# Second layer of the experts computed transposed, with stationary weights, in a gated cross-attention block with experts

## The chip, the cores and the metric

One core of one Trainium2 chip. The metric is the device time of one execution in microseconds, the median of several runs. Below, TensorE is PE in the profile's rows (PEld its weight loads), DVE is VectorE, ACT ScalarE, POOL GpSimd and SP SyncE.

## What is computed

A cross-attention block, then a mixture of experts, each added to its input with a gain tanh(g). The change touches the experts alone. With 16 batches of 112 tokens of width 256 there are 1792 tokens; each of 8 experts takes the 448 tokens that score highest for it:

```python
xt = x.reshape(n, h)                       # n = 1792, h = 256
S = sigmoid(xt @ Wg).T
G, I = top_k(S, k)                         # k = 448 for each of 8 experts
ex = xt[I]
hid = gelu(einsum('ekh,ehf->ekf', ex, W1) + b1[:, None, :])     # f = 1024
out = (einsum('ekf,efh->ekh', hid, W2) + b2[:, None, :]) * G[..., None]
new_x = zeros_like(xt).at[I.reshape(-1)].add(out.reshape(-1, h))
```

## The kernel before

It is written engine by engine, each with its own instruction stream and semaphores between them. Names: P = 128, S = 112 tokens in a tile, D = 256, E = 8 experts, KD = D/P = 2, KF = 1024/P = 8, CAP = 448 rows of an expert, ST = CAP/S = 4 tiles. The first stage (to about 500 us) is the attention over 16 batches; then comes the choice of tokens, mostly on DVE (to about 536 us), and then the expert stage.

Every product of the expert layers is done three times, since each fp32 operand is split into a high part and a low part (fp32r): `products` (L402 and on, L407 in the rows) issues high x high, high x low and low x high. For each expert:

- POOL gathers its 448 token rows from DRAM (`gather`, L628), four indirect DMAs of 112 rows. PE transposes them (`transpose_ex`, L2148) into two banks, ACT takes the high part (`high_ex`, L1087), DVE the low one (`lows_ex`, L1681).
- `expert_in` on PE: for each of 8 slices f of the hidden width, 2 x 3 products with 128 x 128 of W1 stationary and all 448 rows moving, into one half of bankS. ACT does Gelu with b1 (`hidden`, L1094), DVE splits the result into `hidT` high (L1689) and low (L1691): `split_hidden`. So the hidden rows stand transposed, with the hidden width on the partitions.
- `expert_out` on PE: for each of 4 tiles of 112 rows, 8 x 3 products with 128 x 112 of `hidT` stationary and 256 columns of W2 moving. Tiles 0 and 1 go into bankK, 2 and 3 into bankV (`bankY`). Between the halves `find(e + 2)` (L2138) finds the rows of the expert after the next, by 16 small products with one-hot rows (`hot`, L1661).
- `results` on DVE for each half: one add of b2 out of PSUM over two tiles (L1724) and two multiplies by the gate (L1729). POOL then adds two tiles to the output by indirect DMA (`scatter`, L644). One waits for the scatters of the expert before.
- The weights of the next expert are loaded by SP (`load_expert`, L491, L493), one raw buffer for each layer; ACT takes their high parts (`highs`, L1078, L1081) after its Gelus, DVE the low ones (`low_w1`, L1668; `low_w2`, L1674). b2 of all experts is broadcast to 112 partitions by one DMA of 896 KB before the expert stage; b1 is loaded as rows and transposed once.

The order of the work is written out by hand: on each engine `expert(e, ...)` is one step, experts 2 to 5 run in a hardware loop of two steps, the first and the last two are written out. On DVE a step is: the 8 splits, the tokens' low parts, the one-hot rows, w1's low part, the first half's results, the row numbers (`ids`, L1700 to L1706), w2's low part, the second half's results, the gates of the expert after next (`gates`, L1713, L1715).

Of the kernel before, what the change touches and what calls it, by code (L numbers as in the profile page):

```python
# [50 lines left out]
def flamingo_block_kernel(  # L51
# [93 lines left out]
    with ExitStack() as stack:  # L145
# [26 lines left out]
        b1_rows = sb("b1_rows", [E * KF, P])  # L172
        b1T = sb("b1T", [P, E * KF])
# [101 lines left out]
        b2_all = sb("b2_all", [S, E, D])  # L275
# [17 lines left out]
        y_b = sb("y_b", [S, ST, D])  # L293
# [10 lines left out]
        bankX = (bankP, bankT[0])  # L304

# [11 lines left out]
        b2_in = sem("b2_in")  # L317
        ex_in = [sem("ex_in0"), sem("ex_in1")]
        y_out = [sem("y_out0"), sem("y_out1")]

# [4 lines left out]
        def settle(eng):  # L325


            eng.sem_inc(waited, 1)
# [47 lines left out]
        y_full, y_free, y_done = sem("y_full"), sem("y_free"), sem("y_done")  # L376
        v_exp, gate_sum = sem("v_exp"), sem("gate_sum")

        N_SMALL = 6
# [32 lines left out]
        def _(sp):  # L412
# [39 lines left out]
            sp.dma_start(b1_rows[:, :], b1.rearrange("e (k p) -> (e k) p", p=P)).then_inc(small_in, 16)  # L452
# [33 lines left out]
            sp.dma_start(b2_all[:, :, :], b2.partition_broadcast(S)).then_inc(b2_in, 16)  # L486
# [13 lines left out]
        def _(pool):  # L500
# [132 lines left out]
            def scatter(e, par, n):  # L633
# [51 lines left out]
            scatter(2 * n + 1, 1, n)  # L685
# [5 lines left out]
        def _(act):  # L691
# [382 lines left out]
            def highs(e, par):  # L1074

                wait_for(act, w1_in, 16 * (e + 1))
                wait_for(act, h_full, KF * (e - 1))
                nc.scalar.activation(w1[par][:, 0, :, :].rearrange("p k n -> p (k n)"), raw1[:, :], ACT.Copy).then_inc(w1_high, 1)  # L1078
                wait_for(act, w2_in, 16 * (e + 1))
                wait_for(act, y_full, 2 * (e - 1))  # L1080
                nc.scalar.activation(w2[par][:, 0, :, :].rearrange("p k n -> p (k n)"), raw2[:, :], ACT.Copy).then_inc(w2_high, 1)  # L1081

# [6 lines left out]
            def hidden(e):  # L1089
                for f in range(KF):  # L1090
# [4 lines left out]
                                         bias=b1T[:, bass.ds(e * KF + f, 1)]).then_inc(h_free, 1)  # L1095

            act.wait_ge(b1_full, 1)
            nc.scalar.activation(b1T[:, :], bankT[1][:, 0:E * KF], ACT.Copy).then_inc(b1_done, 1)
# [3 lines left out]
            high_ex(1)  # L1102
            highs(1, 1)
            with act.Fori(0, E // 2 - 1) as n:
                for par in range(2):
                    hidden(2 * n + 1 + par)
                    high_ex(2 * n + 2 + par)
                    highs(2 * n + 2 + par, par)
# [4 lines left out]
        def _(dve):  # L1113
# [570 lines left out]
            def split_hidden(e):  # L1684
                for f in range(KF):
# [540 lines left out]
```

## Time and profile before

| | us |
|---|---|
| median of 3 runs | 735.4 (735.32 to 735.56) |
| the profiled execution's own time | 735.01 |
| its span | 733.2 |
| busy: PE / DVE / ACT / POOL | 668.1 / 578.3 / 492.1 / 345.7 |

The profile is of one execution. Its span leaves out 1.8 us of the time, which lie before the first and behind the last instruction. Times in a row are from the start of the span. A record of PE reaches from an instruction's start to its modelled end and overlaps the next one's, so what a run of products costs is read from the start of one group to the start of the next.

### The profile page before, as it was taken

Reading aid. Unit: us, or ns where it says so; the run is one execution under the profiler, and the core shown is the slowest. Engines: PE = TensorE matmul, PEld = TensorE weight load, DVE = VectorE, ACT = ScalarE, POOL = GpSimd, SP = SyncE. Lnnn points to the kernel's source line nnn. Section 1 sums busy time; section 2 is a strip of 40 time slices with the busy share of each in tenths; the row PEclk is TensorE's granted clock in tenths of the full one; section 3 lists DMA queues with packets and bytes.
Section 4 is the critical chain, followed back from the end, with each engine's and each line's share of the span. In section 5 each row is a group of like instructions: output and inputs, shape, how many; then the busy total and the mean of one; then the engine's idle time right before and its main releaser. Section 6 shows DMA issues by size and latency. Waiting matters only on the chain.

```text
span 733.2 us, 16445 instructions
## 1 busy us (share of the span) xinstructions
PE 668.1 (91%) x5015; PEld 559.3 (76%) x5015; DVE 578.3 (79%) x1577; ACT 492.1 (67%) x1004; POOL 345.7 (47%) x382
## 2 busy tenths in 40 slices
PE   6899999999999999999999999831599999999992
PEld 6667877877877878778778777720489999999992
DVE  7878888888888888888888877468678898888851
ACT  2679888988989989989889899830033454243520
POOL 1644564554654654645646544330043446644433
PEclk8999999999999999999999999965599999999996
DMA  7310050110110101101100000041014446654422
GB/s 209 104 35 1 29 162 14 36 43 16 33 31 27 33 20 39 33 19 33 40 13 6 19 13 8 14 152 46 0 51 140 91 105 162 158 148 105 86 26 25
DMA packets 29863, 42.61 MB, mean 58 GB/s; under 512 B 3472, under 2 KB 23760, under 8 KB 29712
## 3 DMA queue, kind: packets, MB, share of 16 engines
q1 hardware_dynamic: 24192, 34.78, 15.6%
q0 software_dynamic: 5632, 7.34, 6.3%
q8 instruction: 20, 0.33, 0.2%
q14 instruction: 19, 0.16, 0.1%
HBM read 34.78 MB, written 7.34 MB: 57 GB/s over the span
## 4 chain that ended last, share of the span: by engine, by line
PE 84%; DVE 7%; issue 3%; POOL 1%; DMA 1%; ACT 1%; SPq 0%; DVEq 0%; POOLq 0%; ACTq 0%
PE bankK L407 22%; PE bankV L407 21%; PE bankS L407 10%; PE bankO L1895 7%; PE bankP L1879 7%; PE bankS L1869 7%; PE bankT L1845 4%; DVE hit L1596 2%; PE bankT L1800 2%; PE bankT L1854 1%; DMA lat_w<-in_L_xattn_ln_l_b_dram 1%; PE bankO L2138 1%; DVE cand L1604 1%; PE bankT L1927 1%; PE bankP L2148 0%
## 5 line engine op out<-in xcount | busy, mean ns | idle before, releaser
L520 POOL TENSOR_TENSOR rnorm<-ss_max,minus_half 122x8 f32<-122x8 f32 (+1 forms) x80 | 134.9, 1686 | 6.7
L1094 ACT ACTIVATE hid<-bankS,b1T 128x448 f32<-128x448 f32 x64 | 40.7, 636 | 96.7 <-PE bankS L407 95.1
L407 PE MATMUL bankV<-even 128*122 128x512 f32 x384 | 105.2, 410 | 0.0
L407 PE MATMUL bankK<-even 128*122 128x512 f32 x366 | 99.5, 407 | 1.1 <-DVE even L1292 0.7
L1225 DVE CUSTOM_DVE_ANT_0 prob<-bankS,nm 112x488 f32<-112x488 f32 x128 | 82.4, 662 | 18.1 <-PE bankS L1869 15.6
L628 POOL DMA_INDIRECT ex<-tokens_scratch,idx x32 | 42.6, 1332 | 107.5 <-issue 81.0
L764 ACT ACTIVATE prob<-prob,least 112x488 f32<-112x488 f32 x128 | 90.2, 707 | 1.1 <-DVE least L1225 0.9
L518 POOL TENSOR_SCALAR ss_max<-ss 122x8 f32<-122x8 f32 (+1 forms) x80 | 27.8, 347 | 133.8 <-DVE ss L1190 133.7
L771 ACT ACTIVATE prob<-prob,rden 112x488 f32<-112x488 f32 x128 | 84.1, 705 | 0.0
L407 PEld LDWEIGHTS bankK<-even 128*122 128x122 f32 x366 | 63.5, 184 | 22.5 <-issue 6.2
L778 ACT ACTIVATE pT<-bankP 122x448 f32<-122x448 f32 x128 | 69.4, 542 | 15.4 <-PE bankP L1879 13.3
L1190 DVE TENSOR_REDUCE ss<-sq 122x8 f32<-122x512 f32 (+1 forms) x80 | 54.8, 685 | 30.1 <-ACT sq L727 28.1
L407 PEld LDWEIGHTS bankV<-even 128*122 128x122 f32 x384 | 66.6, 186 | 13.1
L1879 PE MATMUL bankP<-ident,prob 112*122 112x112 f32 x512 | 71.7, 262 | 1.6 <-ACT pT L778 1.6
L1879 PEld LDWEIGHTS bankP<-ident,prob 112*122 112x122 f32 x512 | 56.3, 140 | 16.0 <-issue 9.0
L644 POOL DMA_INDIRECT out_dram<-y,idx_y x32 | 50.5, 1578 | 32.4 <-DVE y L1729 23.9
L1869 PE MATMUL bankS<-kT,qT 64*112 64x488 f32 x384 | 58.8, 410 | 0.0
L727 ACT ACTIVATE sq<-bankK 122x512 f32<-122x512 f32 (+1 forms) x76 | 45.5, 599 | 17.7 <-PE bankK L407 17.7
L1895 PE MATMUL bankO<-pT,V 122*64 122x112 f32 x1024 | 56.1, 262 | 0.7 <-ACT pT L778 0.7
L1895 PEld LDWEIGHTS bankO<-pT,V 122*64 122x64 f32 x1024 | 49.3, 137 | 8.7 <-issue 5.5
L735 ACT ACTIVATE kraw<-bankK 122x512 f32<-122x512 f32 (+1 forms) x76 | 45.8, 602 | 0.0
L1208 DVE TENSOR_TENSOR kn<-kraw,rnorm 122x512 f32<-122x512 f32 x64 | 43.8, 684 | 1.5 <-POOL rnorm L520 1.3
(229 smaller groups left out, 1451.8 us busy)
## 6 DMA issues: line engine op xcount, KB each, us to landing
raw<-in_L_ffn_W_dram SPq DMA_DIRECT2D x16, 1024.0 KB, 5.8
ctx_in<-in_ctx_dram SPq DMA_DIRECT2D x16, 375.0 KB
x_in<-in_x_dram SPq DMA_DIRECT2D x16, 112.0 KB
x_res<-in_x_dram SPq DMA_DIRECT2D x16, 112.0 KB, 2.1
out_dram<-x SPq DMA_DIRECT2D x16, 112.0 KB, 1.9
tokens_scratch<-x SPq DMA_DIRECT2D x16, 112.0 KB, 1.9
raw<-in_L_xattn_Wkv_dram SPq DMA_DIRECT2D x2, 512.0 KB, 8.6
b_all<-in_L_ffn_b_dram SPq DMA_DIRECT2D x1, 896.0 KB, 5.3
```

The lines of the kernel that those rows point to most:

```text
L407: mm = nc.tensor.matmul(out, lhs(a), rhs(b), start=first and n == 0, stop=last and n == 2)
L520: nc.gpsimd.tensor_tensor(rnorm[0:rows, m, :], ss_max[0:rows, m, :], minus_half[0:rows, 0:H], ALU.pow).then_inc(rn_done, 1)
L644: nc.gpsimd.indirect_dma_start(out_rows[:, :], bass.IndirectOffsetOnAxis(ap=idx_y[:, par, t:t + 1], axis=0), y[:, par, t, :], None, bounds ...
L735: nc.scalar.activation(kraw[0:rows, m % 2, :], k_bank(slot, m)[0:rows, 0:INNER], ACT.Copy).then_inc(k_free, 1)
L764: nc.scalar.activation(prob[:, h % 4, :], prob[:, h % 4, :], ACT.Exp, bias=least[:, h:h + 1], scale=-1.0, accum_out=den[:, par, h:h + 1]). ...
L771: nc.scalar.activation(prob[:, h % 4, :], prob[:, h % 4, :], ACT.Copy, scale=rden[:, h:h + 1]).then_inc(scaled, 1)
L778: nc.scalar.activation(pT[0:KR, h, :, :], bankP[0:KR, 0:KT * S].rearrange("p (t s) -> p t s", t=KT), ACT.Copy).then_inc(p_free, 1)
L1190: nc.vector.tensor_reduce(ss[0:rows, m, :], sq[0:rows, m % 2, :].rearrange("p (h d) -> p h d", h=H), AX.X, ALU.add).then_inc(ss_done, 1)
L1225: nc.vector.tensor_tensor_reduce(prob[:, h % 4, :], bankS[0:S, h % 2, 0:KP], nm[:, par, :], 1.0, MIN_START, ALU.add, ALU.min, least[:, h:h ...
L1869: last = nc.tensor.matmul(bankS[0:S, side, 0:KP], qT[rows, par, a, pair, :], kT[rows, par, k, pair, :], start=(n == 0), stop=(n == 2), til ...
L1879: last = nc.tensor.transpose(bankP[0:KR, t * S:(t + 1) * S], prob[:, h % 4, t * KR:(t + 1) * KR], ident[0:S, 0:S])
L1895: last = nc.tensor.matmul(bankO[rows, pair * S:(pair + 1) * S], V[0:KR, par, t, h * DH:(h + 1) * DH], pT[0:KR, h, t, :], start=(t == 0), s ...
```

## The change

For experts 0 to 6 the second layer is turned round: 128 x 128 of W2 is stationary and all 448 rows of `hidT` move, 24 products into bankK for the first 128 output columns and 24 into bankV for the others. ACT copies each bank to SBUF as `yT`, with b2 added as a bias of each partition (`copy_y`), PE transposes each half back, four transposes into bankT (`back`), and DVE multiplies 4 x 128 columns out of PSUM by the gates (`results`). b2 is therefore loaded as rows beside b1 and transposed with it. The first half's transposes stand in the middle of the second half's products, the second half's after two slices of the next expert's first layer; on DVE the second half's `results` and `gates` come after the next expert's first split. An expert's four scatters all follow its second half.

The last expert keeps the old form of products (`expert_out_rows`), but each tile has a bank of its own, one DVE instruction (multiply by the gate, add the gated b2) and one scatter as soon as the tile is there.

```diff
-b1_rows = sb("b1_rows", [E * KF, P])
-b1T = sb("b1T", [P, E * KF])
+b_rows = sb("b_rows", [E * (KF + KD), P])
+bT = sb("bT", [P, E * (KF + KD)])
...
-y_b = sb("y_b", [S, ST, D])
+yT = sb("yT", [P, KD, CAP])
+b2_last = sb("b2_last", [S, D])
+b2_gated = sb("b2_gated", [S, ST, D])
...
+bank_last = (bankK[:, :], bankV[:, :], bankS[:, 0, :], bankS[:, 1, :])
...
-    sp.dma_start(b1_rows[:, :], b1.rearrange("e (k p) -> (e k) p", p=P)).then_inc(small_in, 16)
+    sp.dma_start(b_rows[0:E * KF, :], b1.rearrange("e (k p) -> (e k) p", p=P)).then_inc(small_in, 16)
+    sp.dma_start(b_rows[E * KF:E * (KF + KD), :], b2.rearrange("e (k p) -> (e k) p", p=P)).then_inc(small_in, 16)
...
-    sp.dma_start(b2_all[:, :, :], b2.partition_broadcast(S)).then_inc(b2_in, 16)
+
+    sp.dma_start(b2_last[:, :], b2[E - 1:E, :].partition_broadcast(S)).then_inc(b2_in, 16)
...
-            if t % 2 == 0:
-                wait_for(pool, y_done, 2 * e + t // 2 + 1)
+            if each:
+                wait_for(pool, y_done, KD * e + t + 1)
+                settle(pool)
+            elif t == 0:
+                wait_for(pool, y_done, KD * e + KD)
                 settle(pool)
...
+    scatter(2 * n + 1, 1, n, each=True)
...
+    def copy_y(e, c):
+
+        wait_for(act, y_full, KD * e + c + 1)
+        wait_for(act, back_full, KD * (e - 1) + c + 1)
+        nc.scalar.activation(yT[:, c, :], bankY[c][:, 0:CAP], ACT.Identity,
+                             bias=bT[:, bass.ds(E * KF + KD * e + c, 1)]).then_inc(y_copied, 1)
+
+    def after_hidden(e, par):
+
+        high_ex(e + 1)
+        high1(e + 1, 1 - par)
+        copy_y(e, 0)
+        high2(e + 1, 1 - par)
+        copy_y(e, 1)
...
-    def results(e, par, half):
+    def results(e, par, c):
 
         wait_for(dve, gate_sum, 3 * e + 3)
-        tiles = range(2 * half, 2 * half + 2)
-        wait_for(dve, y_full, 2 * e + half + 1)
-
-        wait_for(dve, y_done, 2 * (e - 1) + half + 1)
-        nc.vector.tensor_tensor(y_b[:, tiles[0]:tiles[-1] + 1, :],
-                                bankY[half][0:S, 0:2 * D].rearrange("s (t d) -> s t d", t=2),
-                                b2_all[:, bass.ds(e, 1), :].to_broadcast([S, 2, D]), ALU.add).then_inc(y_free, 1)
-        wait_for(dve, y_free, 2 * e + half + 1)
-        for t in tiles:
-            last = nc.vector.tensor_scalar(y[:, par, t, :], y_b[:, t, :], gate_v[:, par, t:t + 1], None, ALU.mult)
-        last.then_inc(y_done, 1)
-
-    def expert(e, par, n, more=2):
-
-        split_hidden(e)
+        wait_for(dve, back_full, KD * e + c + 1)
+        nc.vector.tensor_tensor(y[:, par, :, c * P:(c + 1) * P], bankT[1][0:S, 0:ST * P].rearrange("s (t d) -> s t d", t=ST),
+                                gate_v[:, par, :].unsqueeze(2).to_broadcast([S, ST, P]), ALU.mult).then_inc(y_done, 1)
+
+    def gate_bias(e, par):
+
+        dve.wait_ge(b2_in, 16)
+        wait_for(dve, gate_sum, 3 * e + 3)
+        settle(dve)
+        for t in range(ST):
+            last = nc.vector.tensor_scalar(b2_gated[:, t, :], b2_last[:, :], gate_v[:, par, t:t + 1], None, ALU.mult)
+        last.then_inc(bias_done, 1)
+        dve.wait_ge(bias_done, 1)
+
+    def result_rows(e, par, t):
+
+        wait_for(dve, y_full, KD * e + t + 1)
+        settle(dve)
+        nc.vector.scalar_tensor_tensor(out=y[:, par, t, :], in0=bank_last[t][0:S, 0:D], scalar=gate_v[:, par, t:t + 1],
+                                       in1=b2_gated[:, t, :], op0=ALU.mult, op1=ALU.add).then_inc(y_done, 1)
...
+    def expert(e, par, n, more=2, first=False):
+
+        split_hidden(e, 0)
+        if not first:
+            results(e - 1, 1 - par, 1)
+            if more:
+                gates(e + 1, 1 - par)
+        for f in range(1, KF):
+            split_hidden(e, f)
...
-        results(e, par, 0)
         if more > 1:
             ids(e + 2, par, n + 1)
         if more:
+            results(e, par, 0)
             low_w2(e + 1, 1 - par)
-        results(e, par, 1)
-        if more > 1:
-            gates(e + 2, par)
...
+    gate_bias(E - 1, 1)
+    for t in range(ST):
+        result_rows(E - 1, 1, t)
...
+    def back(e, c):
+
+        wait_for(pe, y_copied, KD * e + c + 1)
+        wait_for(pe, y_done, KD * e + c)
+        for t in range(ST):
+            last = nc.tensor.transpose(bankT[1][0:S, t * P:(t + 1) * P], yT[:, c, t * S:(t + 1) * S], ident[:, :])
+        last.then_inc(back_full, 1)
...
             last.then_inc(h_full, 1)
+            if f == 1 and not first:
+                back(e - 1, 1)
+
+    def expert_out_rows(e, par):
+
+        wait_for(pe, w2_low, e + 1)
+        for t in range(ST):
+            if t < 2:
+                wait_for(pe, y_copied, KD * (e - 1) + t + 1)
+            for f in range(KF):
+                if t == 0:
+                    wait_for(pe, hid_done, KF * e + f + 1)
+                last = products(bank_last[t][0:S, 0:D], lambda a: hidT[:, a, f, t * S:(t + 1) * S],
+                                lambda a: w2[par][:, a, f, :], f == 0, f == KF - 1)
+            last.then_inc(y_full, 1)
 
     def expert_out(e, par, n, more):
         wait_for(pe, w2_low, e + 1)
-        for half in range(2):
-            if half and more > 1:
+        for c in range(KD):
+            if c and more > 1:
                 find(e + 2)
-            wait_for(pe, y_free, 2 * (e - 1) + half + 1)
-            for t in range(2):
-                rows = (2 * half + t) * S
-                for f in range(KF):
-                    if half == 0 and t == 0:
-                        wait_for(pe, hid_done, KF * e + f + 1)
-                    last = products(bankY[half][0:S, t * D:(t + 1) * D], lambda a: hidT[:, a, f, rows:rows + S],
-                                    lambda a: w2[par][:, a, f, :], f == 0, f == KF - 1)
+            wait_for(pe, y_copied, KD * (e - 1) + c + 1)
+            for f in range(KF):
+                if c == 0:
+                    wait_for(pe, hid_done, KF * e + f + 1)
+                if c and f == KF // 2:
+                    back(e, 0)
+                last = products(bankY[c][:, 0:CAP], lambda a: w2[par][:, a, f, c * P:(c + 1) * P],
+                                lambda a: hidT[:, a, f, :], f == 0, f == KF - 1)
             last.then_inc(y_full, 1)
...
             transpose_ex(e + 1, 1 - par, n + par)
-        expert_out(e, par, n, more)
+        if more:
+            expert_out(e, par, n, more)
+        else:
+            expert_out_rows(e, par)
```

On PE, the end of expert 1 before (written out, the same as in the loop but for register instructions); bankO's rows are `find`:

```order
L407 MATMUL bankK<-odd,hidT 112x256 [waits hid_done]
L407 MATMUL bankK<-odd,hidT 112x256 x2
L407 MATMUL bankK<-odd,hidT 112x256 [waits hid_done]
L407 MATMUL bankK<-odd,hidT 112x256 x26
L2138 MATMUL bankO<-carry_e,onehot 112x20 [waits hot_done,gate_sum,carry_done]
L2138 MATMUL bankO<-carry_e,onehot 112x20 x7
L2138 MATMUL bankO<-carry_e,onehot 112x20 [waits hot_done]
L2138 MATMUL bankO<-carry_e,onehot 112x20 x7
L407 MATMUL bankV<-odd,hidT 112x256 [waits y_free]
L407 MATMUL bankV<-odd,hidT 112x256 x47
```

and now, from the end of bankK's products on:

```order
L410 MATMUL bankK<-hidT,odd 128x448 [waits hid_done]
L410 MATMUL bankK<-hidT,odd 128x448 x2
L2175 MATMUL bankO<-carry_e,onehot 112x20 [waits hot_done,gate_sum,carry_done]
L2175 MATMUL bankO<-carry_e,onehot 112x20 x7
L2175 MATMUL bankO<-carry_e,onehot 112x20 [waits hot_done]
L2175 MATMUL bankO<-carry_e,onehot 112x20 x7
L410 MATMUL bankV<-hidT,odd 128x448 [waits y_copied]
L410 MATMUL bankV<-hidT,odd 128x448 x11
L2194 MATMUL bankT<-ident,yT 112x128 [waits y_done,y_copied]
L2194 MATMUL bankT<-ident,yT 112x128 x3
L410 MATMUL bankV<-hidT,odd 128x448 x12
```

The 96 products of 256 columns are 48 of 448, the wait for `y_free` is one for `y_copied`, and four transposes that wait for ACT's copy stand within bankV's products.

On PE, the start of expert 1 now; before, its products into bankS followed one another with nothing between:

```order
L410 MATMUL bankS<-exT,odd 128x448 [waits h_free]
L410 MATMUL bankS<-exT,odd 128x448 x5
L2194 MATMUL bankT<-ident,yT 112x128 [waits y_done,y_copied]
L2194 MATMUL bankT<-ident,yT 112x128 x3
L410 MATMUL bankS<-exT,odd 128x448 [waits h_free]
```

Four transposes of expert 0's second half stand between its second and third slice.

On DVE, from w2's low part in expert 0 to the second split of expert 1, before (L1724 and L1729 are `results`, L1713 and L1715 `gates`):

```order
L1674 TENSOR_TENSOR odd<-raw,odd 128x2048 [waits w2_high]
L1724 TENSOR_TENSOR y_b<-bankV,b_all 112x512 [waits y_full,gate_sum]
L1729 TENSOR_SCALAR y<-y_b,gate_v 112x256 [waits y_free]
L1729 TENSOR_SCALAR y<-y_b,gate_v 112x256
L1713 TENSOR_TENSOR gate_v<-bankO,gate_s 112x4 [waits y_done,v_exp]
L1715 TENSOR_SCALAR gate_v<-gate_v,tanhs 112x4 [waits gate_sum]
L1689 CAST hidT<-hid 128x448 [waits y_full,h_free]
L1691 TENSOR_TENSOR hidT<-hid,hidT 128x448 [waits hid_high]
L1689 CAST hidT<-hid 128x448 [waits y_full,h_free]
L1691 TENSOR_TENSOR hidT<-hid,hidT 128x448 [waits hid_high]
```

and now, from the last of the row numbers' instructions (L1744 is `results`, L1736 and L1738 `gates`, L1712 and L1714 a split):

```order
L1729 TENSOR_TENSOR gate_s<-bankO,gate_s 112x4 [waits gate_sum]
L1744 TENSOR_TENSOR y<-bankT,gate_v 112x4x128 [waits back_full,gate_sum]
L1697 TENSOR_TENSOR odd<-raw,odd 128x2048 [waits w2_high]
L1712 CAST hidT<-hid 128x448 [waits y_full,h_free]
L1714 TENSOR_TENSOR hidT<-hid,hidT 128x448 [waits hid_high]
L1744 TENSOR_TENSOR y<-bankT,gate_v 112x4x128 [waits back_full,gate_sum]
L1736 TENSOR_TENSOR gate_v<-bankO,gate_s 112x4 [waits y_done,v_exp]
L1738 TENSOR_SCALAR gate_v<-gate_v,tanhs 112x4 [waits gate_sum]
L1712 CAST hidT<-hid 128x448 [waits y_full,h_free]
L1714 TENSOR_TENSOR hidT<-hid,hidT 128x448 [waits hid_high]
```

Each half's three instructions became one; the second half's and the gates moved behind the first split, and wait there for the transposes.

## Rows read from the trace of the kernel before

**Rows 1.** The page: shares of the span by engine, and the chain that ended last.

```profile
PE 668.1 (91%) x5015; PEld 559.3 (76%) x5015; DVE 578.3 (79%) x1577; ACT 492.1 (67%) x1004; POOL 345.7 (47%) x382
...
PE 84%; DVE 7%; issue 3%; POOL 1%; DMA 1%; ACT 1%; SPq 0%; DVEq 0%; POOLq 0%; ACTq 0%
```

**Rows 2.** Expert stage: length, busy PE, PEld, DVE, ACT, POOL, clock, DMA share, GB/s.

```profile
580.00:600.00 20.00, 20.00 (x143) 19.22 (x142) 16.35 (x35) 8.40 (x12) 11.59 (x8) 1.00 0.62 152
```

**Rows 3.** TensorE in order of time, expert 2: start us, us, what.

```profile
586.05 9.87 PE L407 MATMUL bankS<-exT,even 128*128 128x448 f32 x48
595.76 0.55 PE L2148 MATMUL bankP<-ident,ex 112*128 112x112 f32 x4
596.15 0.55 PE L2148 MATMUL bankT<-ident,ex 112*128 112x112 f32 x4
596.46 5.92 PE L407 MATMUL bankK<-even,hidT 128*112 128x256 f32 x48
602.22 0.95 PE L2138 MATMUL bankO<-carry_e,onehot 112*112 x16
603.02 5.82 PE L407 MATMUL bankV<-even,hidT 128*112 128x256 f32 x48
608.68 9.90 PE L407 MATMUL bankS<-exT,odd 128*128 128x448 f32 x48
```

**Rows 4.** All engines in order of time, the end of the program.

```profile
713.95 5.87 PE L407 MATMUL bankV<-odd,hidT 128*112 128x256 f32 x48
...
719.91 0.69 DVE L1724 TENSOR_TENSOR y_b<-bankV,b_all 112x512 f32<-112x512 f32 x1 [4.36 <-issue]
720.64 0.62 DVE L1729 TENSOR_SCALAR y<-y_b,gate_v 112x256 f32<-112x256 f32 x2
722.13 1.45 POOL L644 DMA_INDIRECT out_dram<-y,idx_y  x1 [2.50 <-DVE y L1729]
723.89 1.45 POOL L644 DMA_INDIRECT out_dram<-y,idx_y  x1 [0.30 <-issue]
```

**Rows 5.** The output tensor in the last stretch: from issue to landing.

```profile
DMA to landing us min/median/max: 3.5/3.6/4.7
```

**Rows 6.** TensorE in order of time, first layer of expert 1.

```profile
563.15 10.06 PE L407 MATMUL bankS<-exT,odd 128*128 128x448 f32 x48
```

**Rows 7.** TensorE in order of time, transposes of the first stage.

```profile
315.62 0.54 PE L1800 MATMUL bankT<-ident,z 125*128 125x125 f32 x3
316.00 0.26 PE L1801 MATMUL bankT<-ident,z 112*128 112x112 f32 x1
316.10 0.54 PE L1879 MATMUL bankP<-ident,prob 112*122 112x112 f32 x4
```

**Rows 8.** ACT, DVE and POOL in order of time beside expert 3.

```profile
610.61 0.23 DVE L1715 TENSOR_SCALAR gate_v<-gate_v,tanhs 112x4 f32<-112x4 f32 x1
...
611.41 0.64 ACT L1094 ACTIVATE hid<-bankS,b1T 128x448 f32<-128x448 f32 x1 [0.51 <-PE bankS L407]
...
612.08 0.39 DVE L1689 CAST hidT<-hid 128x448 fp32r<-128x448 f32 x1
...
612.50 0.62 DVE L1691 TENSOR_TENSOR hidT<-hid,hidT 128x448 fp32r<-128x448 f32 x1
...
619.66 0.55 ACT L1087 ACTIVATE exT<-bankT 128x448 fp32r<-128x448 f32 x1
...
620.08 1.93 ACT L1078 ACTIVATE even<-raw 128x2048 fp32r<-128x2048 f32 x1
...
621.41 2.08 DVE L1661 TENSOR_TENSOR onehot<-slot_ids,row_no 112x896 bf16<-112x896 bf16 x2
...
628.35 2.33 POOL L628 DMA_INDIRECT ex<-tokens_scratch,idx  x1 [8.93 <-issue]
```

**Rows 9.** The tile bankT in the expert stage: duration of one in ns, min/median/max.

```profile
L2148 PE MATMUL bankT<-ident,ex x32: 259/259/259, 537.8 to 687.2; 112*128 112x112 f32 x32
```

**Rows 10.** Groups by form in the expert stage: busy us, mean ns, idle before.

```profile
L407 PE MATMUL bankS<-exT,odd 128*128 128x448 f32 x192 | 39.7, 366 | 0.0
```

More of the change, by code:

```diff
@@ L375, in flamingo_block_kernel @@
         first_sent = sem("first_sent")
-        y_full, y_free, y_done = sem("y_full"), sem("y_free"), sem("y_done")
+        y_full, y_copied, back_full, y_done = sem("y_full"), sem("y_copied"), sem("back_full"), sem("y_done")
         v_exp, gate_sum = sem("v_exp"), sem("gate_sum")
-        N_SMALL = 6
+        bias_done = sem("bias_done")
+        N_SMALL = 7
         block = stack.enter_context(nc.Block())
@@ L631, in gather, with scatter @@
                         bounds_check=TOK - 1).then_inc(ex_in[par], 16)
-            def scatter(e, par, n):
+            def scatter(e, par, n, each=False):
                 if par:
@@ L1094, in hidden @@
                     nc.scalar.activation(hid[:, f % 2, :], bankS[:, f % 2, 0:CAP], ACT.Gelu,
-                                         bias=b1T[:, bass.ds(e * KF + f, 1)]).then_inc(h_free, 1)
+                                         bias=bT[:, bass.ds(e * KF + f, 1)]).then_inc(h_free, 1)
             act.wait_ge(b1_full, 1)
-            nc.scalar.activation(b1T[:, :], bankT[1][:, 0:E * KF], ACT.Copy).then_inc(b1_done, 1)
+            nc.scalar.activation(bT[:, :], bankT[1][:, 0:E * (KF + KD)], ACT.Copy).then_inc(b1_done, 1)
             act.wait_ge(b1_done, 1)
@@ L1101, in _ @@
             hidden(0)
-            high_ex(1)
-            highs(1, 1)
+            after_hidden(0, 0)
             with act.Fori(0, E // 2 - 1) as n:
@@ L1760, in _ @@
             hot(1)
-            dve.wait_ge(b2_in, 16)
             lows_ex(0)
@@ L1766, in _ @@
             for par in range(2):
-                expert(par, par, 0)
+                expert(par, par, 0, first=par == 0)
             with dve.Fori(1, E // 2 - 1) as n:
@@ L2126, in _ @@
             nc.tensor.matmul(bankS[0:S, 0, 0:P], ones_b[:, :], before_c[:, :], start=False, stop=True).then_inc(place_full, 1)
-            nc.tensor.transpose(bankT[1][:, 0:E * KF], b1_rows[:, :], ident[0:E * KF, 0:E * KF]).then_inc(b1_full, 1)
+            nc.tensor.transpose(bankT[1][:, 0:E * (KF + KD)], b_rows[:, :], ident[0:E * (KF + KD), 0:E * (KF + KD)]).then_inc(b1_full, 1)
             def find(e):
@@ L2150, in transpose_ex, with expert_in @@
                     last.then_inc(ext_full, 1)
-            def expert_in(e, par, n):
+            def back(e, c):
[4 more added lines that the diff above has]
+                last.then_inc(back_full, 1)
+            def expert_in(e, par, n, first):
                 wait_for(pe, w1_low, e + 1)
@@ L2181, in _, with expert @@
             find(1)
-            def expert(e, par, n, more=2):
-                expert_in(e, par, n)
+            def expert(e, par, n, more=2, first=False):
+                expert_in(e, par, n, first)
                 if more:
                     transpose_ex(e + 1, 1 - par, n + par)
-                expert_out(e, par, n, more)
+                if more:
+                    expert_out(e, par, n, more)
+                else:
+                    expert_out_rows(e, par)
             for par in range(2):
-                expert(par, par, 0)
+                expert(par, par, 0, first=par == 0)
             with pe.Fori(1, E // 2 - 1) as n:
```

27 lines of the change are left out of this document (12 added, 15 removed).

## The prediction

> **What bounds the kernel now.** I read the page's shares, clock row and chain first. TensorE is busy for 91% of the span, and the chain that ended last runs through it for 84% [rows 1]. In a stretch of 20 us of the expert stage TensorE is busy 20.00 us at a granted clock of 1.00 (the 2.4 GHz level), DVE 16.35 us, ACT 8.40, POOL 11.59 [rows 2]. So an expert costs what its TensorE instructions cost, and another engine matters only if its new order makes TensorE wait.
>
> One expert in order of time on TensorE [rows 3]: first layer, 48 products of 448 columns, from 586.05 to 595.76, 9.71 us, 0.2023 us apart; 8 transposes of the next expert's tokens to 596.46, 0.70 us; 48 products of 256 columns into bankK to 602.22, 5.76 us; the 16 small products that find the rows, 0.80 us; 48 of 256 columns into bankV to 608.68, 5.66 us. Together 22.63 us. The second layer is 11.42 us of it, 0.119 us a product. A product of 448 columns does 1.75 times the columns for 1.70 times the time, so column for column the two forms cost nearly the same; what the change saves is that 96 x 256 = 24,576 columns become 48 x 448 = 21,504, since rows of 112 no longer leave 16 of 128 output partitions unused.
>
> After the last product (its record ends at 713.95 + 5.87 = 719.82) come one add of b2 over two tiles (0.69), two multiplies (0.62), 0.87 us from DVE's end to POOL's start, and two scatters that start at 722.13 and 723.89 [rows 4]. The span ends at 733.2, 9.3 us after the last one's start; that a scatter lands 3.6 us after its issue [rows 5] is the first part of this, and the change touches none of it.
>
> **The change, part by part.**
>
> *Second layer, 7 of 8 experts.* Removed: 96 products, 11.42 us. Added: 48 products of 448 columns. Their form (128 stationary columns, 448 moving, same type) is that of the first layer, so 9.71 us. Net -1.71 us an expert, -12.0 us for seven. An upper bound is the slowest first layer, that of expert 1, whose record is 10.06 us [rows 6] where the one above has 9.87 [rows 3]: 9.90 us a run, and -10.6 us. The Trainium skill, "TensorE: Matmul & The Clock Gate", section "Back-to-back issue gap", has a stream of pairs of load and product run at about 131 ns a product for 512 columns and 81 for 128; by it, as an estimate between the two, 448 columns would take 123 ns and 256 take 94, so that this term would be about -22 us; the rows here, 202 and 119 ns, do not agree, and the sum goes by them.
>
> *Transposes back.* Added on TensorE: 2 groups of 4 for each of the seven experts, 14 groups. The trace of before has no transpose of 128 moving columns. From below: the token transposes, 112 columns, four from 595.76 to 596.15 and the eight in 0.70 [rows 3], so 0.35 a group. From above, of pipelined ones: three of 125 columns and one of 112 in the first stage take 315.62 to 316.10, 0.48, of which the three 0.38 [rows 7]. I take 0.40 a group: +5.6 us, with 4.9 and 6.7 as ends. For the far end, not pipelined at all, see the third rival.
>
> *The groups' waits.* The first group (after half of the second product run) waits for ACT's copy of bankK. The copy is like ACT's copy of 448 columns from PSUM, 0.55 us [rows 8]. In front of it in ACT's queue stand the high parts of the tokens and of w1; in the trace w1's is over at 620.08 + 1.93 = 622.0 [rows 8], in an expert whose bankK products start at 608.68 + 9.71 + 0.70 = 619.1 [rows 3] and end 5.76 later, at 624.9; they will end 0.9 earlier, so ACT is ready all the same. TensorE then has 0.80 + 12 x 0.202 = 3.2 us of work before it needs the copy. The second group stands after two of the next expert's eight steps, 2.4 us after bankV's end, and ACT by then has done the high part of w2 (as large as w1's, 1.93 [rows 8]), begun 6 us before. Both waits cost nothing; if ACT came late by more than 2 us, TensorE would wait for the excess.
>
> *DVE.* Per expert two adds and four multiplies (2 x 1.31 [rows 4]) go and two multiplies over 512 elements out of PSUM come; the nearest is the add out of PSUM, 0.69. DVE gets 1.2 us lighter. But one of the two now stands, with the two small gate instructions (0.23 the second, no more the first; 0.4 together), between the first and the second split of the hidden rows. Relative to the expert's start: TensorE ends step 2 at 2.43, the group at 2.83, the multiply runs to about 3.6, the gates to 4.1; the second split could have begun at 3.1 (2.43 and a Gelu of 0.64 [rows 8]) and is 1.0 late. A split pair takes 1.05 us (612.08 to 612.50 + 0.62 = 613.12 [rows 8]) against 1.21 of a TensorE step, so DVE gains 0.15 a step, and the group's 0.40 of TensorE time gives slack too. The Gelu of step 4 needs the second split done: 5.2 against 5.24 for its products; and TensorE needs that Gelu only a step later, 0.55 us of slack. Costed at nothing; the cover is that slack. Finding the rows waits for the one-hot rows of the expert after next, ended at 621.41 + 2.08 = 623.5 [rows 8]; bankK's products will end at 619.1 + 24 x 0.202 = 624.0. The margin shrinks from 1.4 to 0.5 us and holds. The multiply of the first half then waits for its group, about 1 us of idle DVE, and w2's low part behind it is needed 10 us later.
>
> *Scatters.* All four of an expert now follow its second half, about 4.7 us into the next expert. They are about 1.8 us apart (1.76 in [rows 4]) and over by 12 us; POOL's next gather began 628.35 - 608.68 = 19.7 us into its expert [rows 3, 8]. For the last pair: those of expert 6 start 4.7 us in, the last at 10.0, and land by 13.6; the first of expert 7 is ready at 10.1 + 2.8 + 0.05 + 0.4 + 0.87 = 14.3. The wait between them costs nothing, by 0.7 us, and a loss there would be caught up, as tiles come 2.8 us apart and scatters 1.75.
>
> *Last expert.* Its products are unchanged. After the last product: one multiply-add of 256 elements (between 0.31, half of the two multiplies' 0.62, and 0.69, the add of 512 elements; I take 0.42, nearer the multiply, which has as many elements), the same 0.87, one scatter. Its start falls 0.09 + 0.42 + 0.87 = 1.4 us after the last product, where the last one's was 723.89 - 719.82 = 4.1: -2.7 us (-2.4 to -2.8).
>
> *Nothing:* one more small DMA and 16 more rows in b1's transpose and copy, long before they are needed; b2's large load goes, which nobody waited for in the trace.
>
> **Sum.** -12.0 + 5.6 - 2.7 = -9.1 us against the profiled execution's 735.0: 725.9. That execution lies 0.4 below the median of the runs, 735.4; from the median it is 726.3. With all ends: -12.0 + 4.9 - 2.8 = -9.9 (725.5) and -10.6 + 6.7 - 2.4 = -6.3 (729.1).
>
> **Rivals.**
>
> 1. *DVE's new order stalls the first layer.* If the slack is not there, each of seven experts pays the 1.0 us less the group's 0.4, 0.6 x 7 = 4.2 us: 730.5. For it: margins of 0.04 and 0.5 us are small beside semaphore delays I didn't count. Against: two slacks in series, and DVE is idle for 3 us of 20 [rows 2]. 10%.
>
> 2. *The tail does not shorten*, because the last scatter finds its predecessors still in flight or expert 6's scatters land late. Only -6.4: 729.0. Against: a pair 1.76 us apart was taken before, and its second landed as any other [rows 4, 5]. 7%.
>
> 3. *The transposes back do not pipeline, and it ends slower.* A transpose's own record is 259 ns [rows 9], a product's 366 [rows 10] against 202 between starts. If a group inside an accumulating run is drained before and after, it costs 4 x 0.26 + 0.16 = 1.2 us, 14 of them 16.9: -12.0 + 16.9 - 2.7 = +2.2, 737.6. The sign turns at (12.0 + 2.7) / 14 = 1.05 us a group. Against: every group of four in the trace, between products too, took 0.31 to 0.48 [rows 3, 7]. The Trainium skill, "TensorE: Matmul & The Clock Gate", section "Part 4: PE-mode transpose", speaks against this change: it gives about 275 ns for a transpose inside a kernel; 56 of them would be 15.4 us and the sum +0.7, 736.1. Here the record agrees with that figure as a latency, but the starts lie 78 to 127 ns apart [rows 3, 7]. 6%, half of it slower by over 0.2%, half around no change.
>
> **The numbers.** 77% for the forecast. About 0.2%, 1.5 us, is what a measurement of this kernel can tell from no change. The range 724.8 to 730.0 holds the forecast with its ends, 0.7 us beyond the low one, the second rival and the milder half of the first. Faster by over 0.2%: forecast, rivals 1 and 2, 94%; within 3%; slower 3%.
>
> **What would show it.** Right: an expert's period of about 21.7 us (22.63 - 1.71 + 0.80); bankK and bankV products 0.202 us apart; groups of four transposes in about 0.40 with no idle on TensorE before them; the last scatter's start 1.4 us after the last product. Wrong: idle before the first layer's products put down to ACT (rival 1), TensorE groups near 1.2 us (rival 3), or the end more than 9.4 us after the last scatter's start (rival 2).

## The result, and the profile after

The changed kernel takes 727.9 us (median of 4 runs, 725.9 to 730.8), the kernel before 735.5 (4 runs). The ratio is 0.990, 95% interval 0.9877 to 0.9923: faster by 7.6 us and inside the range, where the sum had 9.1. The profiled execution took 727.47 us, its span is 725.7 against 733.2 (-7.5).

TensorE in order of time over expert 2, from its first product to expert 3's:

```profile
583.74 2.59 PE L410 MATMUL bankS<-exT,even 128*128 128x448 f32 x12
586.16 0.60 PE L2194 MATMUL bankT<-ident,yT 128*112 128x128 f32 x4
586.52 7.62 PE L410 MATMUL bankS<-exT,even 128*128 128x448 f32 x36
593.99 0.55 PE L2185 MATMUL bankP<-ident,ex 112*128 112x112 f32 x4
594.37 0.55 PE L2185 MATMUL bankT<-ident,ex 112*128 112x112 f32 x4
594.69 5.10 PE L410 MATMUL bankK<-hidT,even 128*128 128x448 f32 x24
599.62 1.01 PE L2175 MATMUL bankO<-carry_e,onehot 112*112 x16
600.49 2.68 PE L410 MATMUL bankV<-hidT,even 128*128 128x448 f32 x12
603.01 0.60 PE L2194 MATMUL bankT<-ident,yT 128*112 128x128 f32 x4
603.36 2.68 PE L410 MATMUL bankV<-hidT,even 128*128 128x448 f32 x12
605.88 2.59 PE L410 MATMUL bankS<-exT,odd 128*128 128x448 f32 x12
```

These answer to [rows 3]. The period is 22.14 us where it was 22.63; I had said 21.7. No row carries an idle time: TensorE is still the bound. The products into bankK start 4.93 us before the next group, those into bankV 2.52 + 2.52, together 9.97 where I had 9.71. Each group of four transposes occupies 0.35 or 0.36 between its own start and the next product's.

The end, in order of time, answering to [rows 4]:

```profile
708.89 5.88 PE L410 MATMUL bankS<-odd,hidT 128*112 128x256 f32 x48
714.93 0.48 DVE L1761 SCALAR_TENSOR_TENSOR y<-bankS,gate_v,b_gated 112x256 f32<-112x256 f32 x1 [2.38 <-PE bankS L410]
716.29 1.45 POOL L652 DMA_INDIRECT out_dram<-y,idx_y  x1 [1.41 <-DVE y L1761]
```

The last scatter starts 716.29 - 714.77 = 1.5 us after TensorE's last record ends, where it was 4.1.

From the two traces the 7.5 us split thus: the expert stage on TensorE, from expert 0's first product to the end of the last, 179.8 us before (540.03 to 719.82) and 175.1 now (539.70 to 714.77), -4.7; from there to the end 13.4 and 10.9, -2.5; everything ahead of the stage -0.3, which lies within the spread of that part between executions (last section) and is not the change's doing as far as is shown.

### The profile page after: what moved, and what is told of

It is laid out like the page before. It is cut to its first block, busy times and chain, and to the rows that moved or that the text cites. A ratio compares the mean times of both kernels' runs of the same rounds, so it can differ in the third digit from the quotient of the medians.

```text
span 725.7 us, 15902 instructions
## 1 busy us (share of the span) xinstructions
PE 664.2 (92%) x4735; PEld 549.0 (76%) x4735; DVE 569.3 (78%) x1551; ACT 501.2 (69%) x1018; POOL 349.9 (48%) x382
## 4 chain that ended last, share of the span: by engine, by line
PE 85%; DVE 7%; issue 2%; ACT 1%; DMA 1%; POOL 1%; SPq 0%; POOLq 0%; DVEq 0%; ACTq 0%
PE bankK L410 21%; PE bankV L410 20%; PE bankS L410 11%; PE bankO L1932 7%; PE bankP L1916 7%; PE bankS L1906 7%; PE bankT L1882 4%; DVE hit L1619 2%; PE bankT L1837 2%; PE bankT L1891 1%; DMA lat_w<-in_L_xattn_ln_l_b_dram 1%; PE bankO L2175 1%; PE bankT L2194 1%; DVE cand L1627 1%; PE bankT L1964 1%
## 5 line engine op out<-in xcount | busy, mean ns | idle before, releaser
L633 POOL DMA_INDIRECT ex<-tokens_scratch,idx x32 | 48.1, 1504 | 96.3 <-issue 73.0
L1119 ACT ACTIVATE hid<-bankS,bT 128x448 f32<-128x448 f32 x64 | 40.7, 636 | 41.0 <-PE bankS L410 34.0
L652 POOL DMA_INDIRECT out_dram<-y,idx_y x32 | 48.9, 1529 | 32.3 <-DVE y L1744 15.5
```

The source lines that it names most:

```text
L633: nc.gpsimd.indirect_dma_start(ex[:, par, t, :], None, tokens[:, :], bass.IndirectOffsetOnAxis(ap=idx[:, par, t:t + 1], axis=0), bounds_ch ...
L652: nc.gpsimd.indirect_dma_start(out_rows[:, :], bass.IndirectOffsetOnAxis(ap=idx_y[:, par, t:t + 1], axis=0), y[:, par, t, :], None, bounds ...
```

## The experiments

The runs of one kernel spread by some 2 us to either side (the kernel before, 26 runs on one chip: 732.8 to 737.4), so what is worth less is read from the profiled executions: the stage from expert 0's first product to expert 7's, seven periods. The stage is 158.5 us before, 153.5 in the changed kernel and 153.4 in a second execution of that (e9 below), and 158.5 in e2, whose seven experts are those of before.

**The two parts apart.** e1 gives the changed kernel the old end of the last expert; two tiles share a bank again, `result_pair` adds b2 over the two and multiplies each by its gate, and the scatters wait for a pair. Of the diff, the part on DVE:

```diff
-    for t in range(ST):
-        result_rows(E - 1, 1, t)
+    for half in range(2):
+        result_pair(E - 1, 1, half)
```

> The changed kernel, but the last expert ends as before the change: two tiles to a bank, one add of b2 and two multiplies for each pair, the scatters after each pair. Theory A (the gain is the sum of two separate parts, shorter TensorE work in seven experts and 2.4 us less after the last product): 2.4 us longer than the changed kernel in the span (728.1 against 725.7), all of it between TensorE's last product and the last scatter's start (4.1 us instead of 1.5). Rival B (the new end is short only because the scatters of the expert before moved, or the last pair's would have been caught up anyway): less than 1 us longer.

e2 gives the kernel before the new end alone (`expert_out_rows`, `gate_bias`, `result_rows`, `each=True`).

> The kernel before, with the new end of the last expert alone (a bank, one multiply-add and one scatter for each tile). Theory A: 2.4 us less than before, span 730.8, TensorE's time in the experts unchanged (period 22.6 to 22.7 us), last scatter 1.5 us after the last product. Rival B: no change beyond 0.5 us, since it needs the turned layer. Neither: if the four separate scatters collide with each other, slower.

In e1 the old end shows again, and the stage is 153.5 us:

```profile
709.85 5.88 PE L410 MATMUL bankV<-odd,hidT 128*112 128x256 f32 x48
715.83 0.69 DVE L1763 TENSOR_TENSOR b_gated<-bankV,b_last 112x512 f32<-112x512 f32 x1 [4.34 <-PE bankV L410]
716.56 0.61 DVE L1768 TENSOR_SCALAR y<-b_gated,gate_v 112x256 f32<-112x256 f32 x2
718.06 1.45 POOL L653 DMA_INDIRECT out_dram<-y,idx_y  x1 [2.17 <-DVE y L1768]
719.82 1.45 POOL L653 DMA_INDIRECT out_dram<-y,idx_y  x1 [0.30 <-issue]
```

719.82 - 715.73 = 4.1 us. From the stage's start to the end of the span e1 takes 188.5 us, the changed kernel 186.0: +2.5. e2's stage is 158.5 us as before, and from its start to the end it takes 190.5 where the kernel before takes 193.2: -2.7. So e1 is 4.7 us shorter than before in this stretch and e2 2.7, together 7.4 where the changed kernel is 7.2 shorter: in the profiled executions the parts are separate and add up, and rival B falls. The medians agree in sign but are smaller: e1 0.996 of before (0.9938 to 0.9982), 2.3 us, e2 0.9974 (0.9957 to 0.9990), 2.1 us. Only the profiled executions can be taken apart; of e1's runs the slower ones show a lower mean granted clock (733.3 to 733.8 us at 0.948 and 0.949, 728.5 at 0.956), which the last section comes back to.

**What a transpose back costs.** e3 issues each group twice, e4 issues one of the four.

```diff
-    for t in range(ST):
+    for t in list(range(ST)) * 2:
```

and for e4, which leaves three of four tiles untransposed and whose DVE multiply reads the one block for all four:

```diff
-    for t in range(ST):
-        last = nc.tensor.transpose(bankT[1][0:S, t * P:(t + 1) * P], yT[:, c, t * S:(t + 1) * S], ident[:, :])
+    last = nc.tensor.transpose(bankT[1][0:S, 0:P], yT[:, c, 0:S], ident[:, :])
```

> The changed kernel with each group of transposes back issued twice (same source, same bank; the result is the same). Theory A (TensorE is the bound without gaps, and the shortfall of 1.6 us against the prediction is mostly that a group costs 0.44 us, since the product behind it is recorded as starting 0.03 us after the last transpose and then lasts 0.29 us instead of 0.20): 14 more groups at 0.44, +6.2 us, span 731.9; the period 22.0 becomes 22.9. Rival C (a group costs the 0.355 us that lie between its first start and the next product's, the shortfall is waits for ACT and DVE, which further work on TensorE would hide): +5.0 us or less. Rival D (groups inside a run drain the array, 1.2 us each): far more than +6.

> The changed kernel with one transpose instead of four in each group; three of four tiles are not transposed, and DVE multiplies the one tile's block four times, the same 512 elements. Theory A: 42 transposes fewer at 0.109 to 0.111 us, -4.6 us, span 721.1, period 21.4. Rival C: what is left of waits for ACT's copy and for DVE shows, -3.7 us or less, with idle before the products that follow.

TensorE in order of time at the start of expert 4, in e3:

```profile
629.72 2.59 PE L410 MATMUL bankS<-exT,even 128*128 128x448 f32 x12
632.14 1.03 PE L2194 MATMUL bankT<-ident,yT 128*112 128x128 f32 x8
632.93 7.53 PE L410 MATMUL bankS<-exT,even 128*128 128x448 f32 x36
640.30 0.55 PE L2185 MATMUL bankP<-ident,ex 112*128 112x112 f32 x4
```

and in e4:

```profile
625.47 2.58 PE L410 MATMUL bankS<-exT,even 128*128 128x448 f32 x12
627.89 0.27 PE L2193 MATMUL bankT<-ident,yT 128*112 128x128 f32 x1
627.92 7.96 PE L410 MATMUL bankS<-exT,even 128*128 128x448 f32 x36
635.72 0.55 PE L2185 MATMUL bankP<-ident,ex 112*128 112x112 f32 x4
```

From the group's start to the next product one transpose takes 0.03 us, four take 0.36, eight 0.79: the slope is 0.109 us, and four cost 0.44, not 0.36. The first product behind a transpose is recorded as starting 0.03 us after it, and to its successor 0.29 us go by instead of 0.20: the group's last 0.09 us stand in the product's row. Expert 6 of the changed kernel, which has no row search, shows it with twelve products before a group and twelve behind it:

```profile
687.86 2.60 PE L410 MATMUL bankV<-hidT,even 128*128 128x448 f32 x12
690.29 0.60 PE L2194 MATMUL bankT<-ident,yT 128*112 128x128 f32 x4
690.64 2.68 PE L410 MATMUL bankV<-hidT,even 128*128 128x448 f32 x12
```

The first twelve take 690.29 - 687.86 = 2.43 us. The others take 2.52, to the next product's start at 693.16.

e3's stage is 159.0 us, +5.5 over 13 groups, 0.42 each, and a wait is gone from it (below). Rivals C and D fall.

e4's stage is 151.1 us: -2.4, where 39 transposes fewer should have given -4.3. The last 36 products of the first layer show where it went: 635.72 - 627.92 = 7.80 us, in e3 7.37. ACT and DVE beside them in e4:

```profile
628.79 0.68 DVE L1744 TENSOR_TENSOR y<-bankT,gate_v 112x512 f32<-112x512 f32 x1
629.50 0.64 ACT L1119 ACTIVATE hid<-bankS,bT 128x448 f32<-128x448 f32 x1 [0.68 <-PE bankS L410]
629.58 0.16 DVE L1736 TENSOR_TENSOR gate_v<-bankO,gate_s 112x4 f32<-112x4 f32 x1
629.77 0.23 DVE L1738 TENSOR_SCALAR gate_v<-gate_v,tanhs 112x4 f32<-112x4 f32 x1
629.94 0.39 DVE L1712 CAST hidT<-hid 128x448 fp32r<-128x448 f32 x1
630.37 0.70 DVE L1714 TENSOR_TENSOR hidT<-hid,hidT 128x448 fp32r<-128x448 f32 x1
...
631.25 0.63 ACT L1119 ACTIVATE hid<-bankS,bT 128x448 f32<-128x448 f32 x1 [1.11 <-DVE hidT L1714]
```

The Gelu of the fourth step waits for DVE's second split, which ends at 631.07. That is the first rival of the prediction, at 0.43 us in expert 4. e7 tests it: e4 with the gates (0.4 us) moved.

```diff
     for f in range(1, KF):
+        if f == 4 and more and not first:
+            gates(e + 1, 1 - par)
         split_hidden(e, f)
```

> One transpose instead of four in each group (as in e4, three of four tiles are not transposed), and on DVE the two gate instructions of the next expert moved from before the second split to before the fifth. In e4 TensorE stood for 0.4 us at the fourth to sixth step of the first layer. Theory F (that was DVE, 1.0 us late after the results and the gates, with the slack that the three missing transposes used to give gone): the lateness shrinks by 0.4, the gap of 0.29 us ahead of the sixth step goes or falls under 0.1, periods 21.4 to 21.5 instead of 21.7 to 21.8. Rival G (the gap is something else, as a register wait on TensorE): unchanged periods.

The periods fall to 21.31 to 21.38 us (e4: 21.65 to 21.81, experts 1 to 5), the 36 products take 637.94 - 630.58 = 7.36 us. The stage is 148.9: now -4.6 against the changed kernel, the 39 transposes at 0.11 (4.3) and the little wait that it had itself. Theory F holds. The medians don't show this step (e4 0.9867 of before, 0.9841 to 0.9894; e7 0.9879, 0.9856 to 0.9902): e7's stage started at 542.3 us and e4's at 538.5, for reasons ahead of it. The view of waits over 565 to 690 us (total us, times, longest) has this of ACT's Gelus and DVE, and of TensorE's weight loads and the Gelus, in the changed kernel:

```profile
ACT hid L1119 <- DVE hidT L1714: 5.3, 8, 0.8
PEld bankS L410 <- ACT hid L1119: 0.3, 2, 0.2
```

in e4:

```profile
ACT hid L1119 <- DVE hidT L1714: 8.8, 11, 1.1
PEld bankS L410 <- ACT hid L1119: 2.3, 6, 0.5
```

in e7:

```profile
ACT hid L1119 <- DVE hidT L1714: 1.3, 2, 0.6
```

with no row of the loads, and in e3 neither row. The wait grows as the transposes go and is gone when they double: their time on TensorE is DVE's slack, as the prediction had it, and in the changed kernel it nearly covers the lateness. In experts 2 and 4 it falls short: the last 36 products take 7.47 us there, and 7.37 in e3. In expert 4, which starts at 627.93:

```profile
632.83 0.70 DVE L1714 TENSOR_TENSOR hidT<-hid,hidT 128x448 fp32r<-128x448 f32 x1
633.70 0.64 ACT L1119 ACTIVATE hid<-bankS,bT 128x448 f32<-128x448 f32 x1 [0.77 <-DVE hidT L1714]
634.39 1.76 PEld L410 LDWEIGHTS bankS<-exT,even 128*128 128x128 f32 x9 [0.16 <-ACT hid L1119]
```

The second split ends at 633.53, 5.60 us into the expert; the fourth step's Gelu and then TensorE's weight loads wait for it.

**Columns or loads.** e5 cuts the turned products in two, 96 of 224 columns with the same columns in all:

```diff
+for r in range(2):
+    cols = slice(r * CAP // 2, (r + 1) * CAP // 2)
     for f in range(KF):
...
-        last = products(bankY[c][:, 0:CAP], lambda a: w2[par][:, a, f, c * P:(c + 1) * P],
-                        lambda a: hidT[:, a, f, :], f == 0, f == KF - 1)
+        last = products(bankY[c][:, cols], lambda a: w2[par][:, a, f, c * P:(c + 1) * P],
+                        lambda a: hidT[:, a, f, cols], f == 0, f == KF - 1)
```

> The changed kernel with the turned products cut in two: 224 columns at a time, so 96 products with 128 stationary columns where there are 48 of 448, the same number of columns in all; the first half's transposes stand after three quarters of the second bank's time at the earliest. Theory A1 (a product costs its columns plus about 15 ns, as 202 ns for 448 at 2.4 GHz shows): 96 x 0.108 = 10.4 us instead of 9.7, +0.7 us an expert, +4.7 us in seven, period 22.7. Rival E (a floor set by loading the stationary operand: before, 256 columns took 0.113 to 0.120 us with 112 stationary columns): 0.118 or more each, +1.6 us an expert and +11 us, period 23.6, slower than the kernel before; then the change gains because it loads half as often, not because it moves fewer columns.

```profile
645.70 5.60 PE L410 MATMUL bankK<-hidT,even 128*128 128x224 f32 x48
651.14 0.95 PE L2175 MATMUL bankO<-carry_e,onehot 112*112 x16
```

5.44 us for 48, less the 0.07 that belong to the transposes ahead (the first one lasts 0.19 instead of 0.11): 0.112 us each. Stage 160.8, +7.3 over the changed kernel, between A1 and rival E. Median 1.002 of before (1.000 to 1.004): the whole gain is lost. In e8 below, products of 448 columns lie 374 ns apart at the half clock, which is one column a cycle at 1.2 GHz. At one a cycle and 2.4 GHz, 224 columns are 93 ns, 256 are 107 and 448 are 187; the spacings are 112, 118 and 202, so a product costs 11 to 19 ns beyond its columns, most for the shortest. The gain of the turned form, 1.6 us an expert, is thus both: 12.5% fewer columns (10.2 us to 9.0, 1.3 of it), and 48 times 15 ns of extra instead of 96 times 11 (0.3 of it). Turned but cut in two, the 96 products take 10.7 us, and the 0.5 that they save is less than the transposes cost. Whether the 19 ns are the load of 128 stationary columns showing, this doesn't settle. The Trainium skill, "TensorE: Matmul & The Clock Gate", section "LDWEIGHTS (loading the stationary operand)", puts a load at the stationary columns over 1.2 per ns, so, as an estimate, 107 ns for 128: by that, 93 ns of moving columns could not cover it and 187 could, and taken alone the 112 ns here would fit. The token transposes do not: each of them loads 128 stationary columns too, for 112 moving ones, and eight take 0.70 us [rows 3] and 0.07 in the row behind them, 96 ns each. So 107 ns is not a floor for every load here. No run varied the stationary columns alone, and the cause of the extra stays open.

**The last expert turned too.** e6 uses `expert_out` for it, then `back`, `results` and four scatters.

> The changed kernel with the last expert turned as well, its four scatters after the second half. Theory A: TensorE's products 1.6 us shorter in it, but after the last one come ACT's copy 0.64, a group of transposes 0.44, a multiply 0.69, 0.87 to POOL, and four scatters 1.76 apart before the last starts (5.3): 8 us instead of 1.5, +6.5 - 1.6 + 0.4 for the group inside the run = +5.3 us against the changed kernel, span 731.0. Rival: if the scatters' issue is hidden, about the same as the changed kernel.

What follows the last product, with the first and the last of the four scatters:

```profile
716.27 0.63 ACT L1097 ACTIVATE yT<-bankV,bT 128x448 f32<-128x448 f32 x1 [4.66 <-PE bankV L410]
716.96 0.65 PE L2195 MATMUL bankT<-ident,yT 128*112 128x128 f32 x4 [0.72 <-ACT yT L1097]
717.72 0.69 DVE L1746 TENSOR_TENSOR y<-bankT,gate_v 112x512 f32<-112x512 f32 x1 [3.11 <-PE bankT L2195]
719.61 1.45 POOL L652 DMA_INDIRECT out_dram<-y,idx_y  x1 [12.32 <-issue]
...
724.88 1.45 POOL L652 DMA_INDIRECT out_dram<-y,idx_y  x1 [0.30 <-issue]
```

192.0 us from the stage's start to the end, +6.0 where I expected +5.3: nothing hides what follows the last product. Median 0.9985 of before (0.9967 to 1.0002). Keeping the old form there, with a scatter for each tile, is worth 6 us.

**Towards a better kernel.** e8 is the changed kernel with the gates moved as in e7 and with DVE's preparation for experts 3 to 7 behind expert 0's first layer; on TensorE the row search waits for the preparation in its new place:

```diff
-spread(2, E)
+spread(2, 3)
...
+    if first:
+        spread(3, E)
     if more:
         results(e, par, 0)
```

> The changed kernel with the gates moved on DVE as in e7, and the one-hot preparation of experts 3 to 7 (2.7 us of DVE ahead of expert 0's first split) moved behind expert 0's first layer, only expert 2's stays there. Nothing is left out. Theory F: the first expert's first layer 9.75 us instead of 10.20, the gaps of 0.06 to 0.08 us in experts 2 and 4 gone: 0.45 + 0.15 = 0.6 us less in the expert stage, no clear difference in the median. Rival: the moved preparation makes TensorE's finding of expert 2's or 3's rows wait, no gain or up to 1 us lost.

Its stage is 154.3 us, 0.8 longer than the changed kernel's instead of 0.6 shorter, through a longer first layer of expert 0; the median, 0.9914 of before (0.9894 to 0.9934), can't tell. So three more went together: e9, the changed kernel again; e10, e8's kernel again; e11, e8's with eight unused products (`warm(8)`) after `find(1)`.

> The changed kernel itself once more, as a yardstick on the same chip as e10 and e11. The first stage's length has varied by up to 3.8 us between the profiled executions, with the number of stretches in which TensorE's clock was granted at half (1.2 GHz). Theory H (that is the runs' spread, not the experts): the expert stage takes 153.5 us from the first product of expert 0 to the first of expert 7 as before, whatever the median.

> The kernel of e8 once more. In e8 the first ten products of expert 0 ran 374 ns apart at a granted clock of 0.5, which cost 1.6 us and hid the 0.45 us that the moved preparation was to give. Theory I (the drop comes by chance of the moment, not from the edit): this time expert 0's first layer takes 9.75 us and the stage to expert 7 is 152.9 us. Rival J (the edit brings TensorE's start so near to idle time that the drop comes each time): 11.3 us again.

> The kernel of e8 with eight more products of a 128 x 128 identity into an unused bank after the rows of expert 1 are found, where TensorE stands for 1.0 us until the tokens' low part is there; they compute nothing that is used. Both I and J: the clock stays granted in full, first layer 9.75 us. If they are longer than the wait they cost up to 0.3 us before expert 0.

TensorE's first layer of expert 0 in e8, and in e10, the same kernel again:

```profile
539.65 11.50 PE L410 MATMUL bankS<-exT,even 128*128 128x448 f32 x48 [0.81 <-DVE exT L1704]
```

```profile
540.43 9.95 PE L410 MATMUL bankS<-exT,even 128*128 128x448 f32 x48 [0.81 <-DVE exT L1704]
```

and 540 to 544 us in each, in the columns of [rows 2]:

```profile
540.00:544.00 4.00, 4.00 (x14) 3.58 (x13) 2.07 (x7) 0.78 (x3) 2.64 (x3) 0.59 0.10 33
```

```profile
540.00:544.00 4.00, 3.57 (x18) 3.35 (x19) 2.99 (x12) 2.10 (x3) 2.17 (x2) 1.00 0.11 32
```

In e8 the granted clock there was 0.59, a mean of the 1.2 and the 2.4 GHz level, and the layer took 11.34 us; in e10 it was 1.00 and the layer took 9.79 (changed kernel: 10.20). So the drop isn't the edit's doing each time (I, not J); one repeat doesn't say how often it comes. e10's stage is 152.7 us, 0.65 less than e9's 153.4, as expected: 0.4 in expert 0's first layer, and in experts 2 and 4 the last 36 products take 7.36 us each, without the wait. So the first rival costs the changed kernel itself some 0.1 us in each of these two. In the medians it can't be told: e10 0.9901 of before (0.9879 to 0.9923), e9 0.9900 (0.9879 to 0.9921), e11 0.9905 (0.9882 to 0.9928). In e11 the eight extra products took 1.8 us in place of a wait of 1.0, more than I had allowed, and clock and first layer were as in e10; the clock never dropped there in e10 either, so whether they protect it is not shown.

## Why the prediction came out as it did

The direction, the bound and both mechanisms were as forecast: TensorE all but without idle time, the product of 448 columns at 202 ns, a shorter end by a separate cause. The sum was -9.1 us; -7.5 came between the profiled executions, of which 0.3 lie ahead of the stage and are spread. Nearly all that was off was off in the same direction, and the result lies in the range because the forecast had room on that side. By its steps:

- **Second layer, -12.0 us: too much.** I took 11.42 us from the starts of the groups [rows 3]. But the first product behind transposes or behind the row search carries 0.07 us of theirs, twice an expert; the 96 products themselves cost 11.28 (117.5 ns each). Taken with 9.70 for the 48 (9.97 less three times 0.09) the term is -1.58 an expert, -11.1.
- **Transposes back, +5.6: too little.** For the same reason a group read from its start to the next start came out at 0.35 to 0.40; it costs 0.44, 14 of them 6.2 us (e3, e4). My upper end, 0.48, held it.
- **Not in the sum:** behind the token transposes and the row search the first product now carries 0.09 where it carried 0.07, 0.3 us in all; the waits for DVE, about 0.1 us in each of experts 2 and 4; and 0.1 in the row searches. Against these, expert 1's first layer lost the 0.17 us that made it the slowest [rows 6]. Together -11.1 + 6.2 + 0.3 + 0.2 + 0.1 - 0.2 = -4.5, where the stage lost 4.7. Expert 2 stands for all in this sum, and in odd experts the old second layer took 0.08 us more (573.75 to 579.48 and 580.28 to 586.05 us in expert 1); so the account is good to some 0.2 us, not better.
- **DVE's new order, nothing: nearly right, with a step wrong.** I had the second split done 5.2 us after the expert's first product, against 5.24 for the fourth step's products. It was done at 5.60 (expert 4, above): the multiply started 0.5 us after the group where I had allowed 0.1. So the first of the two slacks was not there, and the second, 0.55 us, caught all but the 0.1. That the lateness is there and the transposes cover it, e4 and e7 show.
- **ACT's copies, scatters, row search:** no wait of TensorE for a copy. The copy took 0.64 us, not 0.55. The row search took 0.80 or 0.81 us in most experts, 0.87 and 0.84 in experts 2 and 4. There its margin to the one-hot rows was 0.51 us, as forecast, and 0.56 to 0.58 in experts 1, 3 and 5; in e10 it was 0.57 in expert 2, and the search took 0.80. So 0.5 us came out as forecast and was not quite enough.
- **The end, -2.7: -2.5 came.** The multiply-add took 0.48 us, not 0.42; POOL's 0.87 held, and the last scatter's landing and what follows took 9.4 us, not 9.3.
- **The rivals.** 1 exists, behind a slack that all but holds; its sign, weight loads waiting for ACT, is there with 0.3 us in all, and it shows with 2.3 when the slack is taken away. 2 falls with e1 and e2. 3 falls with e3: a group inside an accumulating run costs 0.109 us a transpose, eight as well as four. The Trainium skill's 275 ns for a 128 x 128 bf16 transpose inside a kernel ("TensorE: Matmul & The Clock Gate", "Part 4: PE-mode transpose") is, for the fp32 ones here, close to the length of one record, 272 ns in the median; what one costs the engine in a stream is 109.
- **A slip.** The estimate of 94 ns for 256 columns in the paragraph on the second layer is not what a straight line between 81 and 131 ns gives, which is 98, and the term by it about -24 us. The sum did not use it.

## What to carry to other kernels

On a TensorE that never stands, count the columns and the instructions of a form before its shape: turning a product so that the long side moves paid here because 16 of 128 stationary columns had been empty (1.3 us an expert) and half the products went (0.3), and of the 1.6 us the transposes back took 0.9. Read what a short group costs from two sizes of it, not from its start to the next: the row behind it hides part. And work that is added to the bound engine can be the slack of another: take it away again and look who appears.

## What the runs showed of the hardware

- The time ahead of the expert stage varies, and goes with TensorE's granted clock: the stage started at 538.4 and 538.5 us in e3 and e4, 539.7 to 540.8 in most, 542.2 and 542.3 in e5, e6 and e7, 543.6 in e11 (0.8 of it its extra products). Of the 26 runs of the kernel before, the four with a mean granted clock of 0.958 took 732.8 to 733.1 us, the ten at 0.949 to 0.951 took 735.0 to 737.4. Stretches of the first stage in e4 and then in e11, in the columns of [rows 2]:

```profile
30.00:40.00 10.00, 6.68 (x39) 4.83 (x40) 6.98 (x12) 6.27 (x13) 4.38 (x4) 1.00 0.03 11
474.00:484.00 10.00, 5.29 (x58) 4.53 (x58) 4.51 (x12) 4.34 (x8) 3.61 (x8) 0.88 0.16 47
```

```profile
30.00:40.00 10.00, 7.24 (x35) 5.29 (x32) 5.72 (x10) 5.36 (x11) 4.44 (x5) 0.83 0.02 8
474.00:484.00 10.00, 6.91 (x53) 6.09 (x53) 3.69 (x11) 3.62 (x6) 2.55 (x7) 0.66 0.12 35
```

The granted clock is 0.83 and 0.66 instead of 1.00 and 0.88, where TensorE is busy for 5.3 to 7.2 us of 10. The stretches are cut at the same times, not at the same instructions, so they don't say which came first. This, with a drop such as e8's, is as large as the effects that the smaller experiments looked for, and is why they were read from the stage alone. It was seen, not varied.

- A split's cast on DVE took 0.67 us instead of 0.39 where a scatter on POOL had started 0.6 us before (at 633.45 in the changed kernel, 630.99 in e4). What it does to DVE's slack wasn't tried.
